# Twenty expert slots instead of 23: three slots shared by two experts, in two column halves of the array

**Profile.** One profiled execution on the slowest core, in us unless ns is written; L12 is line 12 of the kernel. 1 busy time (PEld: TensorE's weight loads), 2 busy tenths in 40 slices (PEclk: granted clock), 3 DMA queues, 4 the chain that ended last, 5 costly groups with the idle time before them and its releaser, 6 DMA issues. The chain is left out here.

```text
span 331.3 us, 8667 instructions
## 1 busy us (share of the span) xinstructions
PE 311.9 (94%) x3061; PEld 273.5 (83%) x3061; DVE 150.4 (45%) x334; ACT 135.7 (41%) x369; POOL 157.0 (47%) x397
## 2 busy tenths in 40 slices
PE   7899999999999999878998999999999999999990
PEld 6677778888887788658897999999999999999990
DVE  2657887778778888875641111121121112112200
ACT  2565555555555565443421323342222334222220
POOL 5788667667777756685347223322222321111111
PEclk9999999999999999999999999999999999999997
DMA  5992555455400110741467864555665554555000
GB/s 156 323 348 86 162 160 160 161 160 160 160 34 34 35 36 32 269 140 41 159 239 270 300 196 178 180 185 179 247 204 191 174 195 145 161 192 193 12 0 0
DMA packets 28696, 51.84 MB, mean 156 GB/s; under 512 B 3117, under 2 KB 18607, under 8 KB 28528
## 3 DMA queue, kind: packets, MB, share of 16 engines
q1 hardware_dynamic: 24720, 43.00, 38.0%
q0 software_dynamic: 2944, 8.13, 8.7%
q10 hardware_dynamic: 992, 0.17, 0.3%
HBM read 45.01 MB, written 7.21 MB: 158 GB/s over the span
## 5 line engine op out<-in xcount | busy, mean ns | idle before, releaser
L1104 PE MATMUL scores_all<-w_sb,hT 128*128 x368 | 83.0, 379 | 0.3 <-issue 0.3
L1104 PEld LDWEIGHTS scores_all<-w_sb,hT 128*128 128x128 f32 x368 | 68.3, 190 | 9.0 <-issue 0.6
L390 POOL DMA_INDIRECT out<-y_sb,scatter_i x23 | 23.1, 1006 | 107.9 <-DVE y_sb L824 101.7
L515 ACT ACTIVATE hT<-scores_all,b_sb 128x128 f32<-128x128 f32 x96 | 27.5, 368 | 53.8 <-PE scores_all L1089 53.2
L515 ACT ACTIVATE hT<-bank,b_sb 128x128 f32<-128x128 f32 x88 | 25.3, 368 | 54.7 <-PE bank L1089 54.4
L1089 PE MATMUL scores_all<-xeT,w_slot 128*128 128x128 f32 x384 | 45.3, 275 | 0.6 <-issue 0.6
L1089 PEld LDWEIGHTS scores_all<-xeT,w_slot 128*128 128x128 f32 x384 | 44.8, 192 | 1.3 <-issue 0.8
L1089 PE MATMUL bank<-xeT,w_slot 128*128 128x128 f32 x352 | 41.6, 276 | 1.0 <-issue 0.6
L1089 PEld LDWEIGHTS bank<-xeT,w_slot 128*128 128x128 f32 x352 | 41.0, 192 | 1.7 <-issue 1.2
L809 DVE COPY xeT<-bank 128x256 f32<-128x256 f32 x20 | 8.5, 425 | 66.6 <-PE bank L1075 66.6
L625 DVE TENSOR_REDUCE peaks<-scores_all 128x16 f32<-128x2048 f32 x16 | 36.6, 2291 | 0.4 <-PE scores_all L866 0.2
(11 more groups left out here) (155 smaller groups left out, 422.9 us busy)
## 6 DMA issues: line engine op xcount, KB each, us to landing
w_slot<-in_w SPq DMA_DIRECT2D x23, 1024.0 KB, 5.7
w_sb<-in_w SPq DMA_DIRECT2D x8, 1024.0 KB, 5.8
records<-record SPq DMA_DIRECT2D x16, 256.0 KB, 2.3
gathered<-in_x SPq DMA_DIRECT2D x3, 512.0 KB, 7.8
gathered<-in_ctxT SPq DMA_DIRECT2D x3, 512.0 KB, 7.5
b_sb<-in_b SPq DMA_DIRECT2D x1, 1024.0 KB, 10.6
gathered<-records,gather_i POOLq DMA_INDIRECT x23, 4.5
out<-y_sb,scatter_i POOLq DMA_INDIRECT x23, 2.4
```

Of the source, the lines that this page charges most:

```text
L390: g.indirect_dma_start(out=out[:, :], out_offset=bass.IndirectOffsetOnAxis(ap=scatter_i[:, s:s + 1], axis=0), in_=y_sb[:, s % Y_RING], in_ ...
L515: ins = a.activation(hT[:, s % 2, c], H_BANK[s % 2][c // 4][:, P * (c % 4):P * (c % 4 + 1)], ACT.Gelu, bias=b1_sb[:, bass.ds(e * FC + c, 1)])
L1104: ins = t.matmul(Y_BANK[s % 2][:, 0:D], hT[:, s % 2, c], w2_flat[:, bass.ds(e * (FC * D) + c * D, D)], start=(c == 0), stop=(c == FC - 1))
```

**Old kernel.**

- median of 3 runs: 334.1 us (333.82 to 334.18)
- span of the profiled execution: 331.3 us
- PE busy: 311.9 us, 94%
- DVE, ACT, POOL busy: 150.4, 135.7, 157.0 us
- moved by DMA: 51.84 MB, mean 156 GB/s; in the busiest of 40 equal slices of the span 348 GB/s

**Computes.**

```python
x = x + attention(layernorm(x), ctx_1024)
h_in = layernorm(x)
expert_id = argmax(h_in @ wr + br, axis=-1)
h = gelu(einsum('bsh,ehf->ebsf', h_in, w1) + b1, approximate=False)
y = einsum('ebsf,efh->ebsh', h, w2) + b2
out = x + einsum('ebsh,bse->bsh', y, one_hot(expert_id, 8))
```

**Change tried.** There are 17 slots of 128 rows for one expert each, and three packed slots whose two halves of 64 rows each have an expert of their own. The order is full slots 0 to 13, then packed, full, packed, full, packed, full. The tail of each expert's tokens that no full slot takes goes to the six halves. In a packed slot the up product has the tokens as weights (64 columns of the array for each half) and w1 as the moving operand (512 columns), so its result has the tokens on the partitions: it is copied to SBUF and transposed in eight pieces (`turn_pre`). GELU runs on 64 columns at a time, 16 instructions in place of 8, and down has 16 products on 64 columns of the array instead of 8 on 128. w1 goes through three buffers (the third lies in memory that the softmax used), and the second half's w2 is loaded beside the resident ones, over the attention weights. The tables have 16 classes in place of 8, and VectorE and TensorE name the packed slots' tokens while slots 3 to 5 run.

```diff
-    SLOTS = (NTOK + E * (P - 1)) // P
+    HALF = P // 2
+    FULL = 17
+    PACKED = 3
+    HALVES = 2 * PACKED
+    SLOTS = FULL + PACKED
+    COLS = FULL + HALVES
+    ORDER = [*range(14), 17, 14, 18, 15, 19, 16]
...
+                    if n == 2:
+                        sp.wait_ge(sm["x1_done"], NB)
+                    if n >= 3:
+                        old = LOADS[n - 3][0]
+                        if packed(old):
+                            sp.wait_ge(sm["pre_ready"], 2 * (BEFORE[old] + 1))
+                        else:
+                            sp.wait_ge(sm["hT_ready"], 2 * (old + 1))
+                    sp.dma_start(w1_bufs[n % 3], w1[bass.ds(e, 1)].rearrange("o (c p) f -> p (o c) f", p=P))\
+                        .then_inc(w1_in[n % 3], 16)
+
+                def load_second_down_weights(s):
+                    col = experts_of(s)[1]
+                    sp.reg_load(reg, slot_e_i[0:1, col:col + 1])
+                    e = nc.s_assert_within(sp.snap(reg), 0, E - 1)
+                    if BEFORE[s] > 0:
+                        sp.wait_ge(sm["ye_ready"], max(t for t in range(s) if packed(t)) + 1)
+                    sp.dma_start(w2_second, w2[bass.ds(e, 1)].rearrange("o (c p) d -> p (o c) d", p=P))\
+                        .then_inc(sm["w2_second_in"], 16)
...
+                def take_pre(s):
+                    if BEFORE[s] > 0:
+                        dve.wait_ge(sm["hT_ready"], 2 * (max(t for t in range(s) if packed(t)) + 1))
+                    for g in (0, 1):
+                        dve.wait_ge(sm["pre_ready"], 2 * BEFORE[s] + g + 1)
+                        v.tensor_copy(pre[:, 512 * g:512 * (g + 1)], H_BANK[s % 2][g][:]).then_inc(sm["pre_taken"], 1)
...
+            def name_packed_tokens(bank):
+                pe.wait_ge(sm["halves_chosen"], 1)
+                for b in range(NB):
+                    for i in (0, 1):
+                        ins = t.matmul(bank[HALF * i:HALF * (i + 1), HALF:HALF + PACKED], spot_hot[:, b],
+                                       half_chosen[:, b].rearrange("p (k i) -> p i k", i=2)[:, i],
+                                       start=(b == 0), stop=(b == NB - 1))
...
+            def up_packed(s):
+                n = FIRST_LOAD[s]
+                for i in (0, 1):
+                    pe.wait_ge(w1_in[(n + i) % 3], ((n + i) // 3 + 1) * 16)
+                pe.wait_ge(sm["xeT_taken"], s + 1)
+                pe.wait_ge(sm["gelu_done"], (s - 1) * 2)
+                for g in (0, 1):
+                    for c in range(KC):
+                        for i in (0, 1):
+                            ins = t.matmul(H_BANK[s % 2][g][HALF * i:HALF * (i + 1), :], xeT[:, s % 2, c, HALF * i:HALF * (i + 1)],
+                                           w1_bufs[(n + i) % 3][:, c, 512 * g:512 * (g + 1)], start=(c == 0), stop=(c == KC - 1))
+                    ins.then_inc(sm["pre_ready"], 1)
+
+            def turn_pre(s):
+                for g in (0, 1):
+                    pe.wait_ge(sm["pre_taken"], 2 * BEFORE[s] + g + 1)
+                    for f in range(4):
+                        ins = t.transpose(H_BANK[s % 2][g][:, P * f:P * (f + 1)], pre[:, 512 * g + P * f:512 * g + P * (f + 1)], ident[:])
+                    ins.then_inc(sm["hT_ready"], 1)
...
-                    ins = t.matmul(Y_BANK[s % 2][:, 0:D], hT[:, s % 2, c],
-                                   w2_flat[:, bass.ds(e * (FC * D) + c * D, D)],
+                    ins = t.matmul(Y_BANK[s % 2][0:rows, 0:D], hT[:, s % 2, c, 0:rows], w2_flat[:, bass.ds(e * (FC * D) + c * D, D)],
                                    start=(c == 0), stop=(c == FC - 1))
+                    if packed(s):
+                        ins = t.matmul(Y_BANK[s % 2][HALF:P, 0:D], hT[:, s % 2, c, HALF:P], w2_second[:, c],
+                                       start=(c == 0), stop=(c == FC - 1))
...
                     if s + 1 < SLOTS:
-                        up(s + 1)
+                        if packed(s + 1):
+                            if BEFORE[s + 1] == 0:
+                                pe.wait_ge(sm["slots_done"], 3)
+                            up_packed(s + 1)
+                        else:
+                            up(s + 1)
                     if s + 2 < SLOTS:
                         turn_xe(s + 2)
-                    down(s, (reg0, reg1)[s % 2])
+                    if s == EARLY + 2:
+                        name_packed_tokens(IDS[1])
+                    if s + 1 < SLOTS and packed(s + 1):
+                        down(s, reg, (0,))
+                        turn_pre(s + 1)
+                        down(s, reg, (1,))
+                    else:
+                        down(s, reg)
```

More of the change, by code:

```diff
@@ L38, in cross_attention_moe_kernel @@
     EARLY = 3
-    LATE = SLOTS - EARLY
+    LATE = FULL - EARLY
     WARM = 20
+    ORDER = [*range(14), 17, 14, 18, 15, 19, 16]
+    CLASSES = 2 * E
+    NO_CODE = 1e5
+    assert sorted(ORDER) == list(range(SLOTS))
+    assert (NTOK + E * (P - 1)) // P <= FULL + HALVES
+    assert (NTOK + E * (HALF - 1)) // HALF <= 2 * FULL + HALVES
     assert FIRST * P - E * (P - 1) > (EARLY - 1) * P
@@ L62, in cross_attention_moe_kernel @@
         b2_sb = sb("b2_sb", [P, E * D])
-        wq_sb, wk_sb, wv_sb, wo_sb = (sb(n, [P, KC, D]) for n in ("wq_sb", "wk_sb", "wv_sb", "wo_sb"))
+        w_attn = sb("w_attn", [P, 4, KC, D])
+        wq_sb, wk_sb, wv_sb, wo_sb = (w_attn[:, i] for i in range(4))
+        w2_second = w_attn[:].rearrange("p w c d -> p (w c) d")
         wr_sb = sb("wr_sb", [P, KC, E])
@@ L176, in cross_attention_moe_kernel, with packed, experts_of @@
         record_out = [sem(f"record_out{i}") for i in range(RECORDS)]
-        w1_in = [sem("w1_in0"), sem("w1_in1")]
+        w1_in = [sem(f"w1_in{i}") for i in range(3)]
         gathered_in = [sem(f"gathered_in{i}") for i in range(SLOTS)]
         y_out = [sem(f"y_out{i}") for i in range(Y_RING)]
+        def packed(s):
+            return ORDER[s] >= FULL
+        def experts_of(s):
+            item = ORDER[s]
+            return [item] if item < FULL else [FULL + 2 * (item - FULL) + i for i in (0, 1)]
+        LOADS = [(s, col) for s in range(SLOTS) for col in experts_of(s)]
+        FIRST_LOAD = [next(n for n, (t, _) in enumerate(LOADS) if t == s) for s in range(SLOTS)]
+        BEFORE = [sum(packed(t) for t in range(s)) for s in range(SLOTS)]
         STAGES = ((0, FIRST, FIRST), (FIRST, NB, 13))
@@ L251, in _ @@
                 sp.wait_ge(sm["slots_done"], 2)
-                for s in range(EARLY, SLOTS):
-                    load_up_weights(s)
+                for n in range(EARLY, len(LOADS)):
+                    if LOADS[n][1] == FULL:
+                        sp.wait_ge(sm["slots_done"], 3)
+                    load_up_weights(n)
+                    s = LOADS[n][0]
+                    if packed(s - 1):
+                        load_second_down_weights(s - 1)
         @block.gpsimd
@@ L517, in gelu, with gelu_packed @@
                 ins.then_inc(sm["gelu_done"], 1)
+            def gelu_packed(s, half, reg, reg_b):
+                experts = [nc.s_assert_within(a.snap(r), 0, E - 1) for r in (reg, reg_b)]
+                if half == 0:
+                    act.wait_ge(sm["ye_ready"], s - 1)
+                act.wait_ge(sm["hT_ready"], s * 2 + half + 1)
+                for c in range(half * 4, half * 4 + 4):
+                    for i, e in enumerate(experts):
+                        at = P * (c % 4) + HALF * i
+                        ins = a.activation(hT[:, s % 2, c, HALF * i:HALF * (i + 1)], H_BANK[s % 2][c // 4][:, at:at + HALF], ACT.Gelu,
+                                           bias=b1_sb[:, bass.ds(e * FC + c, 1)])
+                ins.then_inc(sm["gelu_done"], 1)
             def take_xe(s):
@@ L571, in _ @@
                 act.wait_ge(sm["slots_done"], 2)
[L572 to L575, removed]
+                with nc.scalar.register("second_expert_act") as reg_b:
+                    for s in range(EARLY, SLOTS):
+                        first = experts_of(s)[0]
+                        if first == FULL:
+                            act.wait_ge(sm["slots_done"], 3)
+                        a.reg_load(reg, slot_e_i[0:1, first:first + 1])
+                        if packed(s):
+                            a.reg_load(reg_b, slot_e_i[0:1, first + 1:first + 2])
+                            gelu_packed(s, 0, reg, reg_b)
+                            gelu_packed(s, 1, reg, reg_b)
+                        else:
+                            gelu(s, 0, reg)
+                            gelu(s, 1, reg)
         @block.vector
@@ L723, in name_slots, with count_tiles @@
[L723 to L733, removed]
+            def count_tiles():
+                link(v.tensor_scalar(n2_sh[:], n2_i[:], 7, None, ALU.logical_shift_right))
+                link(v.tensor_copy(tiles2[:], n2_sh[:]))
+                v.tensor_tensor(late_ends[:, 0, PAD:PAD + E], tiles2[:, 0:E], used[:, 0:E], ALU.subtract)
```

(56 more changed lines are left out.)

140 lines of the change are left out of this document (101 added, 39 removed).

**Estimate beforehand.** The prediction took TensorE to bound the kernel where the change acts. Its sum was 334.1 - 21.1 (three slots) + 3.7 (transposes) + 1 (names) + 0.5 (tables) + 0.5 (weights) = 318.7 us, range 316 to 324.

**After the run.** Change in run time: -5.2%.

The changed kernel takes 316.55 us (median of 4 runs, 315.83 to 317.28) beside 334.14 us for the kernel before (333.82 to 334.95): a ratio of 0.9477, 95% interval 0.9454 to 0.9499. Measured again beside other kernels it took 318.09 us (316.95 to 319.41, ratio 0.953, interval 0.9503 to 0.9558), so 0.5% is what such a median can move from one measurement to the next. The forecast was 318.7 us, range 316 to 324.

The account below looks back on a forecast made before the run.

Parts of the forecast that it names:

- What a slot costs: Expert stage on TensorE: 23 y_sb results start from 169.1 to 323.5 us, so a slot takes 154.4 / 22 = 7.02 us.
- The prediction's 21.1: Three slots fewer remove 3 x 7.02 = 21.1 us from TensorE.
- That the halves overlap: Up and down of a packed slot: both halves run side by side, so both products cost about what they cost now.
- strongest way to slower: Column halves don't overlap: each packed slot costs 6.8 us more, 20.4 in all, about 339 us; chance of slower 0.05.
- Transposes: Eight added in each packed slot, 0.11 to 0.19 us each: 1 to 1.5 us a slot, 3.7 in the sum.
- Naming the packed tokens: Packed token names add about 1 us.
- The longer tables: Longer tables add under 0.5 us.
- Weights: 4 MB for each packed slot and its neighbour, near 300 GB/s; third buffer and early gathers should hide it, 0.5 us allowed.

**Why the prediction was right.**

The kernel became 5.2% faster because TensorE, which is busy with matmuls in every microsecond of the steady expert stage, has three slots fewer to work through, and because the two experts of a packed slot run side by side on the two column halves. The kernel before with 20 slots and nothing packed took 313.0 us beside 334.31, so three full slots are worth 21.3 us by the medians and 21.8 by the stretch from first to last result; of these the changed kernel gives back 5.2 us by the same stretch.

**What a slot costs.** The prediction divided the stretch from first to last result by 22 and had 7.02 us. The steady spacing between the results of two slots is 7.25. The mean is lowered at both ends: the first three spacings (4.2, 5.0 and 11.5 us) are together 1.0 us shorter than three steady ones, the last two (7.03 and 3.45, the last with no next up product in it) 4.0 us shorter than two. The slots that fall away are steady ones: 21.7 us by the spacing, 21.3 to 21.8 as measured. The prediction's 21.1 was 0.2 to 0.7 too small.

**That the halves overlap.** This carried the forecast, and it was read from another product of the same kernel: 512 attention records on 32 columns in 17.3 us. It held. Pairs of 64-column records start 0.01 us apart. The Trainium skill, page TensorEngine Tiling (Array Packing), section Key Properties, states that different tiles can run their weight loads and matmuls in parallel; this trace agrees, by the 0.01 us. With both experts' products put on the same columns, one behind the other, the kernel took 338.0 us, 4.1 more than the 23-slot kernel beside it (333.9): a ratio of 1.0135. The forecast's strongest way to slower, 339 us, was thus the right price of the right condition.

**What the packing adds.** Transposes were forecast at 3.7 us for three slots. The spacings give 3.3 for all that a packed slot costs more, and doing the transposes twice adds 0.87 us a slot, 0.11 for each. The rest, 0.2 us a slot, was not tested. The Trainium skill, page TensorEngine Tiling (Array Packing), section Key Properties, states that a change of tiling mode drains TensorE, which would fit, but no run here isolates it. Naming the packed tokens was forecast at 1 us and takes 1.1. The longer tables were forecast under 0.5 us; no run isolates them, and the 0.2 us by which the first result comes later is less than it moves from one execution to the next.

**Weights.** The forecast allowed 0.5 us, and said that the third buffer hides the traffic. In the packed stretch TensorE doesn't wait for a load; ahead of it 0.5 us is lost at slot 2, where it waits for a gather. With two buffers the changed kernel took 326.1 us, and with the packed slots side by side 335.2, so this was the condition nearest to failing: the gain of 17.6 us needs the third buffer (8 to 10 us of it) and, with this order of issue, the alternation (with the packed slots side by side nothing of the gain was left, since two w1 loads stood in the queue behind a w2 load that had to wait, and TensorE stood still for 8.5 us). The third buffer in the 23-slot kernel changed nothing (ratio 1.0009). The prediction never priced the alternation.

**The sum.** It came to 318.7, and the medians of the same kernel are 316.55 and 318.09. From first to last result the change saves 16.6 us, and the forecast had 15.4 in all. Of the 1.2 us between them, 0.7 is the price of three slots and 0.5 what the packing, the names, the tables and the loads give back (5.2 us in place of 5.7). What the medians add to that, at most 1 us, lies outside this stretch and is no more than the two medians differ; that the 318.09 lies so near to 318.7 is in part luck.

**The other orientation.** The prediction took the new orientation of the up product as given. With w1 kept as the weights and 64 tokens moving it took 325.1 us: a record costs 0.11 us with 64 moving columns as with 128.

**What to carry to other kernels.**

Where TensorE is busy without a gap, count records in the stream and price a unit of work by the steady spacing of its results, not by the stretch divided by their number. Rounding waste can be bought back by giving two small jobs half of the columns each, if the small side becomes the weights, the two halves are issued in turn (runs of four records did no harm here, runs of eight cost 1.76 us), and the loads, which then double for a moment, have a buffer and a neighbouring slot to hide behind. To find the price of "no overlap", put both jobs on the same columns; to issue them one after the other isn't enough.

**What the runs showed of the hardware that was not expected.**

A record for free columns starts past up to three records that wait for busy ones. With 16 records of one half ahead of 16 of the other, the second half began with the 13th; with 8 ahead, with the 5th; with 4 ahead, at once. The times follow: 8 records in a row cost 1.76 us a packed slot (four records at 0.43), 16 in a row 2.6 us (twelve at 0.21). The Trainium skill, page TensorE: Matmul & The Clock Gate, section Part 3: Packing small matmuls — row/col tiling, states that matmuls start and end strictly in program order. These traces differ for the start: a record of the second half starts at 258.79 us and a record issued ahead of it at 259.21. That this is no artefact of the records is borne out by the time: in strict order the second half would have started with the eighth record of the first, seven steps of 0.43 or 3.0 us late (with both halves on the same columns it was 3.4), and it was 1.76. Why three, no run shows.

A record of 64 moving columns under 128 columns of weights takes 0.11 us, the same as one of 128: half the tokens, the same time. TensorE's weight loads were busy for all 6.50 us of a window in that stretch.

After an idle 8.5 us (the run with the packed slots side by side) TensorE came back at the lower of its two levels (1.2 GHz, a granted clock of 0.50 from 299 to 302 us): pairs 0.85 to 0.88 us apart and not 0.43, until full speed returned some 3 us later (1.00 from 304 to 306 us). The first four pairs took 3.2 us in place of 1.7, so the wait cost 1.5 us more than its own length.
